# Complex signal mixing on one core: the first product turned round, its factor spread through DRAM

### Which function is being tuned?

```python
sig = jnp.fft.fft(x, n=S, axis=-1)                     # x: group-normalised input
mask = isoftmax(knowledge_mask, axis=-2)               # softmax of |m|, phase of m
sm = jnp.einsum('bics,jcst->bijct', sig, mask)         # the first product
colA = sig[:, None] * sm                               # sm times sig of node j
tm = jnp.einsum('bjct,jcst->bjcs', sig, mask)
colB = sig[:, :, None] * tm[:, None]
smearA = jnp.fft.irfft(colA[..., :half], n=S, axis=-1) # half = 193
smearB = jnp.fft.irfft(colB[..., :half], n=S, axis=-1)
entangled = jnp.cos(pol) * smearA + jnp.sin(pol) * smearB
y = jnp.sum(mix * entangled + (1.0 - mix) * x[:, :, None], axis=2) / N
```

### Which lines change?

The first product is turned round: the signal is the stationary operand and En moves, so (real/imaginary, batch, node i) lies on the 128 partitions and frequency (193) on the columns. The factor it is multiplied by, the scaled signal of node j, then has to be spread over partitions. For each pair of tiles TensorE transposes it into PSUM right behind the first product of the odd tile (`turn_z`), VectorE copies it to a row buffer (`copy_z`) before it makes the masks of the next tile, the sync engine stores it to DRAM with each row repeated (`spread_z`), and ScalarE, on its own DMA queue, waits for the store and loads it back (`load_z`) in the form the product wants. The mixing factor becomes the scalar operand of VectorE's product, which shrinks from 512 to 386 elements, as do GpSimd's sums; GpSimd's `mixed_signal` goes. Once a channel the sum is turned back by four matmuls (`finish_smears`). GpSimd scales the signal two tiles ahead instead of one. The `groupmean` table goes, its factor being applied by ScalarE.

```diff
--- before.py
+++ after.py
...
-        szT = sb("szT", P, N, SCH, 3 * B)
-        szm = sb("szm", P, 2, 3 * BI)
-        mixX = sb("mixX", P, 2, N, BI)
-        prod = sb("prod", P, 2, 2, 2 * BI)
-        acc = sb("acc", P, 2, 2, 2, 2 * BI)
-        tmall = sb("tmall", P, TMH, PAD)
+        szT = sb("szT", P, SCH, N, 3 * B)
+        zrow = sb("zrow", 2 * 3 * B, HALF)
+        zspread = sb("zspread", P, 2, 2, 2, HALF)
+        prod = sb("prod", P, 2, HALF)
+        acc = sb("acc", P, 2, 2, HALF)
+        shared = sb("shared", P, 4 * P)
+        tail = shared[:, :].rearrange("p (k w q) -> p k w q", k=2, w=2)
+        xT = shared[:, 0:SCH * P].rearrange("p (k q) -> p k q", q=P)
+        tmall = sb("tmall", P, TMH, 2 * TMP)
...
-        mix_d = nc.dram_tensor("mix_rows", (C * N, BI), F32, kind="Internal").ap()
+        z_d = nc.dram_tensor("z_rows", (2, 2, 2, BI, HALF), F32, kind="Internal").ap()
...
-        SMT = IS[:, 768:1024].rearrange("p (k q) -> p k q", q=P)
+        SM = IS[:, 1024 - HALF:1024]
+        Z0 = IS[0:2 * 3 * B, 1024 - HALF - P:1024 - HALF]
+        Z1 = WR[0:2 * 3 * B, 3 * 512 - REST:3 * 512]
...
-            def load_mix(c, par, it):
-
-                wait(eng, szm_ready, past((it - 1) * N))
-                eng.dma_start(mixX[:, par, :, :].rearrange("p n q -> p (n q)"),
-                              mix_d.rearrange("(c n) q -> c (n q)", n=N)[c, :].unsqueeze(0).to_broadcast([P, N * BI])
-                              ).then_inc(mixX_loaded[par], 16)
+            def spread_z(it, p):
+
+                q = it * (N // 2) + p
+                eng.wait_ge(z_copied, q + 1)
+                wait(eng, prod_ready, past(2 * q - 2))
+                for j in range(2):
+                    eng.dma_start(z_d[p % 2, j].rearrange("r (b i) t -> (r b) i t", i=N),
+                                  zrow[(3 * j + 1) * B:(3 * j + 3) * B, :].unsqueeze(1).to_broadcast([2 * B, N, HALF])
+                                  ).then_inc(z_stored, 16)
 
             def refill(l, n, it):
                 for j in range(N):
+                    if j in (2, 4, 6):
+                        spread_z(it - 1, j // 2)
                     eng.wait_ge(Et_ready, past((it - 1) * N + j + 1))
                     load(l, n, j)
...
-                    load_mix(pair * 2 + 1, 1, it + 1)
                     refill(l, pair * 2 + 1, it + 1)
-                    load_mix(pair * 2 + 2, 0, it + 2)
+                    spread_z(it + 1, 0)
                     refill(l, pair * 2 + 2, it + 2)
-            for j in range(AHEAD):
-                eng.wait_ge(Et_ready, past(TILES - N + j + 1))
-                load(0, 0, j)
+                    spread_z(it + 2, 0)
...
+            def load_z(q, p):
+
+                eng.wait_ge(z_stored, past(32 * (q + 1)))
+                for rows in HALVES:
+                    eng.dma_start(zspread[rows, p % 2, :, :, :],
+                                  z_d[p % 2].rearrange("j r q t -> q j r t")).then_inc(z_loaded[p % 2], 16)
...
+                if it is not None and j % 2 == 1 and not (last and j == N - 1):
+                    load_z(it * (N // 2) + (j + 1) // 2, (j + 1) // 2)
                 take_squares(t + AHEAD, j + AHEAD)
...
             def scaled_signal(t, j, signal, bursts):
 
                 eng.wait_ge(zinv_ready, t + 1)
-                eng.wait_ge(tm_psum, past(bursts))
+                wait(eng, tm_psum, bursts)
                 v = signal.rearrange("p k (q i) -> p k q i", i=N)[:, :, :, j]
-                eng.tensor_tensor(szT[:, j, :, 0:3 * B], v, zinv[:, j % 2, :].unsqueeze(2).to_broadcast([P, SCH, 3 * B]),
+                eng.tensor_tensor(szT[:, :, j, :], v, zinv[:, j % 2, :].unsqueeze(2).to_broadcast([P, SCH, 3 * B]),
                                   ALU.mult).then_inc(szT_ready, 1)
-
-            def mixed_signal(t, j, par):
-
-                eng.wait_ge(szT_ready, t + 1)
-                eng.wait_ge(prod_ready, past(t))
-                eng.tensor_tensor(
-                    szm[:, :, :].rearrange("p k (q b i) -> p k q b i", q=3, i=N),
-                    szT[:, j, 0:2, 0:3 * B].rearrange("p k (q b) -> p k q b", b=B).unsqueeze(4).to_broadcast([P, 2, 3, B, N]),
-                    mixX[:, par, j, :].rearrange("p (b i) -> p b i", i=N).unsqueeze(1).unsqueeze(1).to_broadcast([P, 2, 3, B, N]),
-                    ALU.mult).then_inc(szm_ready, 1)
 
             def sum_over_j(t, j, it, par):
                 eng.wait_ge(prod_ready, past(t + 1))
                 eng.wait_ge(acc_done, past(it * ADDS + j - 1))
-                a = acc[:, par, :, :, :]
-                eng.tensor_tensor(a, a, prod[:, :, :, :], ALU.add).then_inc(acc_done, 1)
-
-            def finish_sum(f, it, par):
-
-                eng.wait_ge(acc_done, past(it * ADDS))
+                a = acc[:, par, :, :]
+                eng.tensor_tensor(a, a, prod[:, :, :], ALU.add).then_inc(acc_done, 1)
+
+            def finish_sum(f):
+
                 eng.wait_ge(u_ready, f + 1)
-                eng.sem_inc(pool_gate, 1)
-                a = acc[:, par, :, :, :]
-                eng.tensor_tensor(a, a, prod[:, :, :, :], ALU.add).then_inc(u_added, 1)
-                eng.wait_ge(u_added, past(f + 1))
-                eng.wait_ge(y_psum, past(f))
-                eng.tensor_tensor(Yt[:, :, :], a[:, :, 0, :], a[:, :, 1, :], ALU.add).then_inc(Yt_ready, 1)
+                eng.tensor_tensor(Yt[:, :, :], Yt[:, :, :], tail[:, :, 1, :], ALU.add).then_inc(Yt_ready, 1)
...
+                    if j < N - 2:
+                        scaled_signal(t + 2, j + 2, sigs[par], past(it * TMH))
+                    else:
+                        next_signal(t + 2, j + 2 - N, (it + 1) * TMH)
                     if j == 1:
-                        finish_sum(f, it, 1 - par)
-                    if j < N - 1:
-                        scaled_signal(t + 1, j + 1, sigs[par], it * TMH + (j + 1) // TMJ)
-                    else:
-                        next_signal(t + 1, (it + 1) * TMH)
-                    mixed_signal(t, j, par)
+                        finish_sum(f)
                     if j > 1:
...
             def products_sm(t, j, par):
                 eng.wait_ge(En_ready, t + 1)
                 eng.wait_ge(prod_ready, past(t))
-                for k, n in ((0, P), (1, REST)):
-                    for m in range(SCH):
-                        for ri in range(2):
-                            last = eng.matmul(SMT[0:n, k, :], En[:, j % 2, ri, m, k * P:k * P + n],
-                                              sigs[par][:, m, (1 - ri) * BI:(3 - ri) * BI],
-                                              start=(m == 0 and ri == 0), stop=(m == SCH - 1 and ri == 1))
+                for m in range(SCH):
+                    for ri in range(2):
+                        last = eng.matmul(SM, sigs[par][:, m, (1 - ri) * BI:(3 - ri) * BI], En[:, j % 2, ri, m, :],
+                                          start=(m == 0 and ri == 0), stop=(m == SCH - 1 and ri == 1))
                 last.then_inc(sm_psum, 1)
+
+            def turn_z(t, j):
+
+                eng.wait_ge(szT_ready, t + 2)
+                eng.sem_inc(pe_gate, 1)
+                turn(Z0, szT[:, 0, j:j + 2, :].rearrange("p j q -> p (j q)"))
+                turn(Z1, szT[0:REST, 1, j:j + 2, :].rearrange("p j q -> p (j q)")).then_inc(z_psum, 1)
...
                     products_sm(t, j, par)
+                    if j % 2 == 1 and not (last and j == N - 1):
+                        turn_z(t + 1, (j + 1) % N)
                 if j + 4 >= 0:
                     transpose_squares(t + 4, j + 4)
                 if j + 1 >= 0:
                     if it is not None:
                         scratch_free(j, f, fetch)
+                        if j % 2 == 1 and not (last and j == N - 1):
+                            eng.wait_ge(z_copied, it * (N // 2) + (j + 1) // 2 + 1)
                     transpose_raw(t + 1, j + 1, 1).then_inc(im_ready, 1)
...
-            def finish_smears(it):
+            def finish_smears(it, par):
 
                 eng.wait_ge(mixB_ready, past(it))
                 eng.wait_ge(tm_copied, past(TMH * it))
-                for k in range(2):
+                for k, n in ((0, P), (1, REST)):
                     for h in range(TMH):
-                        last = eng.matmul(IS[:, k * P:(k + 1) * P], tmall[:, h, k * P:(k + 1) * P], mixB[:, h, :],
+                        last = eng.matmul(IS[0:n, k * P:(k + 1) * P], tmall[:, h, k * P:k * P + n], mixB[:, h, :],
                                           start=(h == 0), stop=(h == TMH - 1))
+                eng.wait_ge(acc_done, past(it * ADDS))
+                for k, n in ((0, P), (1, REST)):
+                    for v, to in enumerate((ident, con("turned", ALLP))):
+                        last = eng.matmul(IS[0:n, (2 + k) * P:(3 + k) * P], acc[:, par, v, k * P:k * P + n], to,
+                                          start=(v == 0), stop=(v == 1))
                 last.then_inc(t1_psum, 1)
...
```

(152 more changed lines are left out.)

16 lines of the change are left out of this document (7 added, 9 removed).

### Where does the old version spend its time?

The page is one execution under the profiler, slowest core; times in us unless marked ns, Lnnn a source line. Parts: engine busy times, 40 slices in busy tenths (PEclk is TensorE's granted clock), DMA queues, the critical chain, the costliest instruction groups (busy, mean ns, idle before and its releaser), DMA issues.

```text
span 2878.7 us, 79108 instructions
## 1 busy us (share of the span) xinstructions
PE 2596.6 (90%) x28232; PEld 2431.1 (84%) x28232; DVE 2225.8 (77%) x5216; ACT 2295.7 (80%) x3472; POOL 2510.3 (87%) x2223
## 2 busy tenths in 40 slices
PE   3999999999799999999979999999997999999997
PEld 3888898889689888898868898889886889898896
DVE  5778787787687887878858777787876877878776
ACT  5888888888488888888858888888885888888886
POOL 2999899899499999899959898899995988999997
PEclk8999999999899999999989999999998999999999
DMA  5544444444244444444424444444443444444443
GB/s 182 177 153 163 159 162 164 153 159 160 95 162 157 153 170 157 169 150 156 166 92 153 163 164 161 161 153 161 162 150 108 153 158 162 159 154 165 157 167 101
DMA packets 152268, 444.11 MB, mean 154 GB/s; under 512 B 6964, under 2 KB 8372, under 8 KB 151732
## 3 DMA queue, kind: packets, MB, share of 16 engines
q1 hardware_dynamic: 151860, 438.62, 44.5%
HBM read 437.42 MB, written 1.17 MB: 152 GB/s over the span
## 4 chain that ended last, share of the span: by engine, by line
PE 48%; DVE 19%; issue 12%; POOL 10%; ACT 9%; DVEq 1%; DMA 1%; POOLq 0%; SPq 0%; ACTq 0%
PE IS L646 19%; PE QT L605 6%; PE WR L605 6%; PE WR L662 6%; DVE expT L858 4%; PE IS L723 4%; PE IS L605 4%; ACT wT L403 3%; DVE scr L929 2%; POOL qsum L493 2%; POOL wT L499 2%; ACT expT L411 2%; DVE prod L892 2%; PE IS L742 2%; ACT squares L396 2%
## 5 line engine op out<-in xcount | busy, mean ns | idle before, releaser
L396 ACT ACTIVATE squares<-raw 128x2304 f32<-128x2304 f32 x358 | 756.9, 2114 | 124.2 <-POOL qsum L493 124.2
L493 POOL TENSOR_TENSOR qsum<-squares 128x1152 f32<-128x1152 f32 x357 | 751.9, 2106 | 31.5 <-ACT squares L396 31.5
L411 ACT ACTIVATE expT<-expT,negk 128x384 f32<-128x384 f32 x1065 | 643.0, 607 | 107.6 <-DVE negk L861 104.8
L499 POOL TENSOR_TENSOR wT<-wT,expT 128x768 f32<-128x768 f32 x355 | 649.8, 1830 | 10.2 <-ACT expT L411 10.0
L646 PE MATMUL IS<-sig_even,En 128*128 128x128 f32 (+1 forms) x4608 | 581.6, 285 | 44.9 <-issue 33.2
L858 DVE CUSTOM_DVE_ANT_0 expT<-QT,wT 128x384 f32<-128x384 f32 x1065 | 535.5, 552 | 90.2 <-ACT wT L405 69.4
L646 PEld LDWEIGHTS IS<-sig_even,En 128*128 128x128 f32 (+1 forms) x4608 | 540.6, 172 | 75.5 <-issue 70.9
L403 ACT ACTIVATE wT<-QT,tiny 128x1152 f32<-128x1152 f32 x356 | 432.6, 1215 | 201.8 <-PE QT L605 201.5
L877 DVE TENSOR_TENSOR Et<-IS,wT 128x579 f32<-128x579 f32 x353 | 267.2, 757 | 331.1 <-PE IS L605 328.8
L646 PE MATMUL IS<-sig_odd,En 128*65 128x128 f32 (+1 forms) x3840 | 457.1, 276 | 12.0 <-DVE prod L892 12.0
L605 PE MATMUL QT<-cst,qsum 128*128 128x128 f32 x3204 | 422.1, 276 | 48.8 <-DVE kmax L858 38.5
(11 more groups left out here) (131 smaller groups left out, 3403.4 us busy)
## 6 DMA issues: line engine op xcount, KB each, us to landing
raw<-L_knowledge_mask SPq DMA_DIRECT2D x358, 1152.0 KB, 5.3
mixX<-mix_rows SPq DMA_DIRECT2D x44, 256.0 KB, 3.3
dft<-dft_table SPq DMA_DIRECT2D x1, 1152.0 KB, 16.4
idft<-idft_table SPq DMA_DIRECT2D x1, 768.0 KB, 17.4
xall<-x SPq DMA_DIRECT2D x1, 576.0 KB
out<-xall SPq DMA_DIRECT2D x1, 576.0 KB, 4.8
cst<-consts_table SPq DMA_DIRECT2D x1, 516.0 KB
xall<-x SPq DMA_DIRECT2D x1, 480.0 KB
```

The source lines that it names most:

```text
L396: eng.activation(squares[:, :, :], raw[:, j % RAW, :, :], ACT.Square).then_inc(squares_ready, 1)
L411: e = eng.activation(a, a, ACT.Exp, bias=negk[:, j % 4, k:k + 1], accum_out=zsum[:, j % 4, k:k + 1])
L493: eng.tensor_tensor(qsum[:, j % 2, :, :], v[:, :, :, 0], v[:, :, :, 1], ALU.add).then_inc(qsum_ready, 1)
L499: eng.tensor_tensor(w[:, 0:2, :], w[:, 0:2, :], e[:, 0:2, :], ALU.mult)
```

### How fast was the old version?

| what | before |
|---|---|
| median of three executions | 2883.07 us (2882.53 to 2885.9) |
| the profiled execution: time, span | 2880.53 us, 2878.7 us |
| TensorE (PE) busy | 2596.6 us (90%) |
| GpSimd (POOL) busy | 2510.3 us (87%) |
| ScalarE (ACT) busy | 2295.7 us (80%) |
| VectorE (DVE) busy | 2225.8 us (77%) |
| 16 DMA engines, mean | 154 GB/s, about four to five tenths busy |
| chain that ended last | PE 48%, DVE 19%, issue 12%, POOL 10%, ACT 9% |
| transposes of the squares on PE (128x128) | 3204, 422.1 us busy |
| scratch product before the inverse transform on PE | 384, 53.3 us busy |
| GpSimd: mixed signal, 352 | 300.7 us busy |
| GpSimd: sum over j, 308 | 393.5 us busy |

### What was expected?

The prediction took TensorE to bound the kernel (busy 526.19 of 560.00 us inside a layer); 2883 us - 157 of TensorE work + 115 given back in odd steps made about 2840 us, range 2750 to 2930 us.

### What happened to the run time?

Run time went up by 8.0%.

The changed kernel takes 3114.47 us (median of four, 3091.75 to 3134.85) against 2883.07 us (2882.53 to 2885.9): ratio 1.0798, 95% interval 1.0723 to 1.0874. It is 231 us slower, outside the predicted range. The profiled execution took 3091.75 us.

A forecast was written before the change was run, and what follows sets the result against it.

The forecast's parts named there:

- Store and spread load should just arrive in the step and a half they have, and ScalarE waits little.: z's store to DRAM and load back: claimed to land just in time, with little ScalarE waiting; no time added.
- the strongest way to the other side: Store plus load take longer, ScalarE delays the squares: 0.7 us more per tile, about 3000 us; half, 2920; slower 0.37.
- VectorE has to copy z first: Odd steps: copy before masks makes TensorE's weight transposes wait about 1 us; 176 us at worst, 115 us taken.
- Net -157 us of TensorE work: TensorE: first product -256 us, transposes +46 us, four more matmuls per channel, like a group taking 53.3 us.
- The scaling by columns: First product on TensorE: 1536 to 1158 moving columns, so 581.6 + 457.1 us become about 783 us.
- The two short transposes per pair: Added on TensorE: two per pair of tiles at 0.13 us each, +46 us over 176 pairs.
- brings little by itself: GpSimd, close behind TensorE: losing 300.7 us of mixed signal and a quarter of the accumulation gains little alone.

### Why was the prediction wrong?

I forecast 2840 us, from 2883 us less 157 us of TensorE work plus 115 us given back in the odd steps (those in which the factor z is turned and copied), and nothing for the trip of z through DRAM, which was to be just in time. The kernel took 3114.47 us, 231 us more than before.

**The step that failed: "Store and spread load should just arrive in the step and a half they have, and ScalarE waits little."** The forecast put this term at nothing and named no row for it. In the pair of tiles shown on the timeline the product was ready for its rows 9.1 us after the end of the copy (1527.38 less 1.62 us of wait, against 1516.64), and the trip took 10.7 us. A step and a half, by an estimate from 2883 us over 352 tiles, is 12.3 us, so the time to spare was too large as well. I named its failure as the strongest way to the other side, at 2920 to 3000 us, and gave it too little weight. That sum was also wrong: 0.7 us more for each of 352 tiles is 246 us, and 2840 us would become 3086 us, not 3000. The main cause of the loss is the load that ScalarE issues behind a wait for the store: with that load issued by the sync engine instead, and nothing else changed, the kernel took 2916.88 us, which takes away 198 of the 231 us. Two costs make it up:

- The load lands late. It took 6.2 us (median), because a mask load of 1152 KB had been issued shortly before it (0.8 us in the stretch looked at) and both share the DMA engines. With the mask loads cut to 96 KB it landed in 3.4 us from the same queue, and the kernel took 3021.42 us. With VectorE's product taken off the load altogether (it read a constant table and did not wait) the kernel took 3004.98 us. So this half is about 100 us. In the kernel before, a 256 KB load of the mixing factor, from the sync engine's queue, had landed in 3.3 us. The Trainium skill, DMA: Bandwidth & Descriptors, section "Issuing engines are not separate DMA queues", says that DMAs from different engines run on the same 16 DMA engines and interleave; the trace agrees, 6.2 against 3.4 us.
- ScalarE is held in order. It idled 389 us before the squares, where it had idled 124 us before the change, waiting for GpSimd. With the product off the load, freeing ScalarE of the load as well took the time from 3004.98 to 2908.05 us. Leaving the two issues on it and taking only the store wait away took it to 2924.43 us. So of 97 us about 82 are the wait and 14 the issuing (by the ratios to the kernel before: 1.0429, 1.0143 and 1.0093). The same section of the Trainium skill says that issuing from several engines only saves the sequencer's time; here that time was nearly free, and the wait ahead of it was what cost.

**"VectorE has to copy z first", the odd steps' give-back.** VectorE copies the turned z ahead of the masks of the next tile, so TensorE's transposes of the weights wait longer until VectorE has read the real half out of the same PSUM area. I took 115 us for it, 176 us at worst. Right in mechanism: that wait rose from 88.1 to 273.7 us, by 186 us, above my worst case. As time it cost less than the 115 us, as far as runs show: with the load moved to the sync engine, moving the copy behind the natural masks as well brought the wait from 256.9 to 83.6 us and the kernel from 2916.88 to 2823.41 us (by the ratios to the kernel before, 1.0101 against 0.9787, some 90 us). Those 90 us are the whole gain of the change and more: with them it is 1.0% slower than before, without them 2.1% faster.

**"Net -157 us of TensorE work."** Right in sign, too large. The first product fell from 1038.7 to 866.8 us, not to 783; in the 2823.41 us kernel it took 811.8 us (464.5 + 347.3). The scaling by columns was right at the full clock: a step's first product takes 2.20 us (median) where it took 2.89 us, a ratio of 0.76 against the 0.75 of 1158 to 1536 columns. What I left out is the clock: of the 327 first products that the trace of the changed kernel shows in one piece, 53 took longer, up to 4.2 us, all at a mean granted clock of 0.50 to 0.66, and together they took 84 us more than at the median. The two short transposes per pair took 87.9 us (48.5 + 39.4), not 46: 0.28 and 0.22 us each, where one in the big group, which runs nine in a row, takes 0.13. TensorE's total fell by 64.5 us in the changed kernel and by 127.6 us (2596.6 to 2469.0) in the one of 2823.41 us.

**What GpSimd loses "brings little by itself".** No run tested this alone. It fits that GpSimd lost 431 us of work (2510.3 to 2079.2) and that the best kernel here, at 2823.41 us, gained 62 us.

What stays open: whether ScalarE's hold costs as much while the load still lands late. No run had ScalarE free and the load late, so the two costs, about 100 and 97 us, were each measured on one side only and need not add up.

### What carries over to other kernels?

Here DMAs issued from ScalarE were cheap (14 us in all) when their wait was already satisfied and the issuing ran under the instruction before; behind a wait for another transfer they stopped everything after them on that engine (97 us). So let a queue that can afford it hold the wait, as the sync engine's could in this kernel. Put a transfer that a near consumer needs ahead of bulk loads that have slack; ScalarE's separate queue did not put it there (6.2 us to landing, against 3.4 us). When work moves between engines, look at where the new producer stands in the consumer's order: a half-microsecond copy that waits for TensorE's current product cost some 90 us ahead of masks that did not need it.

### What did the runs show of the hardware?

- Two DMA issues of 193 KB each took ScalarE's queue 1.25 to 1.27 us in the pairs shown. They ran beside the engine's activation when nothing made them wait (squares 0.32 us later), and stood bare when they did (2.33 us of idle).
- The 193 KB load of 772-byte rows landed in 6.2 us (median; at most 9.3 us) when issued from ScalarE's queue shortly behind a 1152 KB load of the sync engine's, and in 3.4 us when that load was cut to 96 KB or issued behind it. In the run with the spread load ahead, the mask loads took 6.6 us instead of 6.0, and no instruction waited for them.
- In two places looked at, TensorE's granted clock fell after a stretch in which the engine idled. In the changed kernel TensorE was busy 0.79 of the 4.00 us from 1757.00, at a granted clock of 1.00; the first product that followed, after a wait of 3.28 us for VectorE's product, took 3.77 us at 0.56, and the next one 2.18 us at 1.00. In the run with the load issued by the sync engine, at the start of a layer's tiles, TensorE was busy 2.98 of 5 us, with waits of 1.43 and 1.33 us around two short transposes, and its next stretch ran at 0.50, the 1.2 GHz level; a stretch just after that is nearly at 2.4 GHz (windows: length, busy us of PE, PEld, DVE, ACT and POOL, PE clock, DMA share, GB/s). Earlier in that layer's start the clock had stood at 0.50 too, in a stretch busy 4.45 of 5 us (1490.00 to 1495.00):

```profile
1495.00:1500.00 5.00, 2.98 (x19) 2.59 (x18) 1.01 (x4) 1.68 (x8) 0.64 (x2) 0.84 0.01 2
1500.70:1506.40 5.70, 5.66 (x20) 5.60 (x21) 3.43 (x10) 1.91 (x6) 4.37 (x4) 0.50 0.42 83
1506.60:1508.70 2.10, 2.10 (x21) 2.10 (x20) 1.11 (x2) 1.70 (x2) 0.00 (x0) 0.97 0.87 287
```

The first product took 4.20 us there and 2.13 us in the next step of the same run. Over the whole kernel the mean granted clock went from 0.972 before to 0.937 in the changed one, and was 0.961 in the 2823.41 us one. The clock does not explain what moving the load to the sync engine gave back: it was 0.938 there.
